# Moving the attention's transfers to SyncE's queue, unit by unit, and inverting the softmax sums one iteration later

## The chip, the cores and the metric

The program runs on one core of a Trainium2 chip. The core has five engines that run side by side, each with its own instruction stream, and wait for each other on semaphores: TensorE (PE, with its weight loads PEld), VectorE (DVE), ScalarE (ACT), GpSimd (POOL) and SyncE (SP). DMA transfers are issued by an engine's stream; here SP, ACT and POOL issue them. The metric is the device time of one execution in microseconds (us).

## What is computed

Two layers on x of shape 8 x 256 x 128. Only layer 0 is touched. It normalizes x and adds two branches to it: an attention with 16 heads of width 64, and a mixture of experts (one shared expert, and 6 picked of 64 small ones for each of the 2048 tokens).

```python
xn = layernorm(x)
q, k, v = heads(xn @ w_q), heads(xn @ w_k), heads(xn @ w_v)
# 4 local heads: buckets of 4 tokens, each with its neighbours
local = softmax(bucket(q) . around(k)) @ around(v)
# 12 sink heads: each bucket sees itself and a mix of all buckets
R = softmax(relu(concat(sum(q), sum(k)) @ sort_w))
sink = softmax(bucket(q) . concat(R @ k, k) * dh ** -0.5) @ concat(R @ v, v)
x = x + concat(local, sink) @ w_out + b_out
x = x + shared_expert(xn) + sum(weight[i] * expert[pick[i]](xn) for i in range(6))
```

Layer 1 is a latent attention and a second, sorted mixture of experts.

## The kernel before

Layer 0 runs as blocks one after the other, and each block ends when all five engines have ended their part of it: `layer_norm`, `route` (which tile of which expert each token goes to, and loads ahead), `bucket_mix` (the matrices R, stored to `mix_dram`), `shared_expert`, and `attention_and_picked`. Meanwhile POOL sends the token rows to their experts' tiles in DRAM: 96 indirect DMAs (`send_rows`, line 347), 30 in `bucket_mix`, 12 in `shared_expert`, 54 in `attention_and_picked`.

`attention_and_picked` takes the batches in four pairs (`bp`). Each pair is first projected by its `chunk_work`: 34 pieces of PE work, each with one copy out of PSUM by ACT or DVE (`take`). `v` pieces write the values `vb`; `k` pieces write keys; `turn` and `kmix` make the mixed keys; `vmix` pieces write the mixed values over `vb`. The values then go through DRAM: `store_own` stores `vb` (one DMA to `vloc`, eight to `vrows`) as soon as the v pieces are out, `store_mixed` stores it again (eight) after the last vmix, and `load_values` loads for each group of four units what PE weighs with (one DMA from `vrows`, two from `vloc`). A copy of vmix waits until all own stores have landed (`own_stored`); a copy of the next pair's v waits until all mixed ones have (`r_stored`).

The attention proper is a loop over 64 units (a unit is half the heads of 64 rows of either batch; 16 units a pair). In iteration n every engine runs its own list: PE `scores`, `turn(n - 3)`, `weigh`, `project_out`; DVE `shift(n)` (mask and row maximum), `invert`, copies; ACT `exp(n)` with the sums of its rows, copies. `invert` takes the reciprocal of the sums; the product with it is POOL's (`by_pool`, units 5 to 38) or DVE's. The pieces of the next pair are spread over the first 14 units of the current one. In units 5 to 37 the 40 steps of the picked experts are spread over the units in the same way (`xt` turn rows, `up`, `ht`, `dn`). All this is written out by hand in `plan`, one list of pieces a unit, that all engines follow, each piece through one of three PSUM banks.

SP's stream follows the same plan: for each step four expert loads (`load_expert`, three buffers, each with a register load of the expert's number ahead of it), one load of rows (`load_rows`, two buffers) and one store of sums. Before its loop it waits until all 96 sends have landed (`scattered`). From unit 40 on POOL gathers the experts' sums back (96 indirect DMAs, line 996, four a unit) into 16 buffers, and DVE adds them (`add_fetched`), each buffer being free for the next gather after that (`summed`).

The attention's own transfers stand in ACT's stream: all of the prologue's ahead of the loop, and `moves(n - 1)` in the loop, which issues them in the iteration after their last piece:

```python
                if 0 < n <= UNITS:
                    moves(n - 1)
```

The lines that matter: 749 expert loads, 785 v pieces, 814 `up`, 906 and 911 the stores, 920 and 922 the value loads, 950 exp, 996 gathers, 1002 scaling of wq and 1003 the memset that gives `prepared`, 1009 the product on POOL, 1038 and 1040 `shift`, 1044 `invert`, 1054 `add_fetched`.

Of the kernel before, what the change touches and what calls it, by code (L numbers as in the profile page):

```python
# [6 lines left out]
P = 128  # L7
# [343 lines left out]
def bucket_mix(nc, xnT, ident, w_q, w_kv, sort_w, mix_dram, send):  # L351
# [7 lines left out]
    with ExitStack() as ctx:  # L359
# [33 lines left out]
        @block.gpsimd  # L393
        def _(pool):
            send(pool, range(0, 30))
# [77 lines left out]
def shared_expert(nc, xnT, res, weights, send):  # L473

    with ExitStack() as ctx:
        s = Space(nc, ctx, "shared")
        w = [s.sb(n, [P, P]) for n in ("gate", "up", "down")]
        hid = [s.sb(f"hid{k}", [P, CH]) for k in range(2)]
        ps_g, ps_u, ps_y = ([s.psum(f"{n}{k}", [P, CH]) for k in range(2)] for n in "guy")
        loaded, up_done, silu_done, hid_ready, down_done, added = (s.sem(n) for n in ("loaded", "up_done", "silu_done", "hid_ready", "down_done", "added"))  # L480
        block = ctx.enter_context(nc.Block())

        @block.sync
        def _(sp):
            for dst, src in zip(w, weights):
                sp.dma_start(dst[:], src).then_inc(loaded, 16)
# [6 lines left out]
        def _(pe):  # L493
# [8 lines left out]
            pe.wait_ge(loaded, 48)  # L502
# [33 lines left out]
def attention_and_picked(nc, xnT, xn, res, ident, masks, mix_dram, vloc, vrows, wq, wk, wv, wo, bo, row, weight, owner, picked, xs, ys, moved, send):  # L536
# [16 lines left out]
    def chunk_work(bp):  # L553
# [40 lines left out]
    order = [w for part in plan for w in part]  # L594
    at = {w: i for i, w in enumerate(order)}
# [14 lines left out]
    with ExitStack() as ctx:  # L610
# [122 lines left out]

        @block.sync
        def _(sp):
# [18 lines left out]

            for g in range(3):
                load_expert(g)
            sp.wait_ge(scattered, 16 * NT * K)
            load_rows(0)
            load_rows(1)
            for n in range(UNITS):  # L760
                for w in plan[n + 1]:
                    if w[0] == "xt" and w[1] + 2 < GROUPS:
                        load_rows(w[1] + 2)
                    if w[0] == "dn" and w[2] == 1:
                        if w[1] + 3 < GROUPS:
                            load_expert(w[1] + 3)
                        store_sums(w[1])

        @block.tensor
        def _(pe):  # L770
# [122 lines left out]
        def _(act):  # L893
            vloc_v = vloc.rearrange("(b r) e -> b r e", r=PT + 2 * HALO)
            rows_v = vrows.rearrange("(g a r) e -> g a r e", a=2, r=64)

            def load_mix(bp):
                if bp:
                    wait_piece(act, ("kmix", bp - 1, SP_ - 1))
                act.dma_start(mixp[:], mix_dram[bp]).then_inc(mixp_loaded, 16)  # L900

            def store_own(bp):
                wait_outs(act, ("v", bp, W - 1, 1))
                act.dma_start(vloc_v[bp, HALO:HALO + PT].rearrange("(u t) e -> u t e", t=W), vb[:, :, 0:LW]).then_inc(own_stored, 16)
                for g in range(GR):
                    act.dma_start(rows_v[bp * GR + g, 0].rearrange("(u t) e -> u t e", t=W), vb[16 * g:16 * g + 16, :, LW:]).then_inc(own_stored, 16)

            def store_mixed(bp):
                wait_outs(act, ("vmix", bp, SP_ - 1))
                for g in range(GR):  # L910
                    act.dma_start(rows_v[bp * GR + g, 1].rearrange("(u t) e -> u t e", t=W), vb[16 * g:16 * g + 16, :, LW:]).then_inc(r_stored, 16)

            def load_values(p):
                bp, g = divmod(2 * p, GR)
                if g == 0:
                    act.wait_ge(own_stored, 16 * (GR + 1) * (bp + 1))
                    act.wait_ge(r_stored, 16 * GR * (bp + 1))
                if p >= 2:
                    act.wait_ge(pv_done, 2 * p - 2)
                act.dma_start(v2s[p % 2][:], vrows.rearrange("(g r) e -> r g e", r=P)[:, 2 * p:2 * p + 2]).then_inc(v_loaded[p % 2], 16)  # L920
                for i in range(2):
                    act.dma_start(v2l[p % 2][:, i, :], vloc_v[bp, 64 * (g + i):64 * (g + i) + P]).then_inc(v_loaded[p % 2], 16)

            def moves(n):
                for w in plan[n + 1]:
                    if w[0] == "v" and w[2:] == (W - 1, 1):
                        store_own(w[1])
                    if w[0] == "vmix" and w[2] == SP_ - 1:
                        store_mixed(w[1])
                    if w[0] == "kmix" and w[2] == SP_ - 1 and w[1] + 1 < BP:  # L930
                        load_mix(w[1] + 1)
                if n % 4 == 2 and n >= 6 and (n + 2) // 4 < UNITS // 4:
                    load_values((n + 2) // 4)

# [25 lines left out]
            load_mix(0)  # L960
            act.wait_ge(prepared, 1)
            for bp in range(BP):
# [907 lines left out]
```

## Time and profile before

| | us |
|---|---|
| median of 3 runs | 1172.77 (1170.64 to 1173.68) |
| the profiled execution | 1170.39 |
| its span, first to last instruction | 1168.6 |
| PE, DVE, ACT, POOL busy in it | 833.9, 584.6, 420.4, 286.3 |
| routing ends, `bucket_mix` begins | 90 |
| `shared_expert` begins | 155 |
| `attention_and_picked` begins | 173 |
| unit 0 begins (mask) | 223 |
| layer 1 begins | 752 |

The span is counted from the first instruction; the execution is 1.8 us longer. A profile line gives the start, the duration, the engine, the source line, the operation with what it writes and reads, and in brackets how long the engine had been idle and what released it. "issue" in brackets means that it waited for nothing that the profile shows, a DMA instruction in its own stream included. ACTq and SPq are DMA instructions in the streams of ACT and SP.

### The profile page before, as it was taken

The page shows a single profiled execution, that of the slowest core. Times are in us where ns is not written, and L with a number is a line of the kernel's source. Part 1 is how long each engine was busy: PE and PEld are TensorE (multiplying, and loading weights), DVE is VectorE, ACT ScalarE, POOL GpSimd, SP SyncE. Part 2 cuts the span into 40 slices and gives each one's busy share as a digit, 9 for nine tenths or more (in the row PEclk, how much of TensorE's full clock was granted, in tenths as well). Part 3 has the DMA queues.
Part 4 walks back from the last instruction along what each step waited for, and adds up shares of the span by engine and source line. Part 5 has one row for each costly group of instructions (what it writes and reads, how often), then busy time and mean ns, then how long its engine had stood idle before and what let it go on. Part 6 is the DMA issues. An engine that isn't in the chain of part 4 may idle for free. (4 is left out here: it accounts for less than half of the span.)

```text
span 1168.6 us, 20683 instructions
## 1 busy us (share of the span) xinstructions
PE 833.9 (71%) x6848; PEld 643.7 (55%) x6849; DVE 584.6 (50%) x1379; ACT 420.4 (36%) x1162; POOL 286.3 (24%) x294
## 2 busy tenths in 40 slices
PE   1205656767969979989695656368999999961980
PEld 1203433546757758767574555335777777751980
DVE  4795541353534535545364666444555555571441
ACT  1003321244535535445343444233444444420340
POOL 0007347730101101111056777000000000006344
PEclk9556877978989989989897888777999999975895
DMA  2913227454566575676625242150000000001112
GB/s 64 405 65 108 72 84 194 109 164 112 185 196 209 160 204 184 184 208 190 171 83 136 82 123 87 38 211 0 2 0 0 0 0 0 1 1 54 47 46 72
DMA packets 87603, 124.14 MB, mean 106 GB/s; under 512 B 17752, under 2 KB 61408, under 8 KB 85984
## 3 DMA queue, kind: packets, MB, share of 16 engines
q1 hardware_dynamic: 56864, 70.38, 18.4%
q10 hardware_dynamic: 23488, 38.02, 11.8%
q0 software_dynamic: 7168, 14.69, 4.3%
q8 instruction: 45, 0.74, 0.3%
q14 instruction: 38, 0.31, 0.1%
HBM read 72.45 MB, written 50.59 MB: 105 GB/s over the span
## 5 line engine op out<-in xcount | busy, mean ns | idle before, releaser
L347 POOL DMA_INDIRECT xs<-ln_xn,l_row x96 | 93.4, 973 | 120.4 <-POOLq L172 64.5
L950 ACT ACTIVATE attn_sm<-attn_sm,attn_neg 128x128 f32<-128x128 f32 x256 | 99.4, 391 | 51.5 <-DVE attn_neg L1040 51.4
L1009 POOL TENSOR_TENSOR attn_sm<-attn_sm,attn_rc 128x512 f32<-128x512 f32 x34 | 35.3, 1039 | 315.4 <-DVE attn_rc L1044 315.4
L996 POOL DMA_INDIRECT ln_xn<-ys,l_row x96 | 94.9, 988 | 36.4 <-issue 23.9
L1499 POOL DMA_INDIRECT xs<-all_xn,all_slot x16 | 15.7, 978 | 290.7 <-DVE all_xn L1549 286.2
L1336 ACT ACTIVATE mla_prob<-mla_ps_s 128x768 f32<-128x768 f32 x64 | 51.9, 811 | 78.1 <-PE mla_ps_s L1256 78.1
L1269 PE MATMUL mla_ps_o<-mla_prob,mla_vpad 128*128 128x256 f32 x256 | 77.5, 385 | 0.0
L823 PE MATMUL attn_ps_a<-attn_we,attn_hT 64*128 64x128 f32 x320 | 51.9, 309 | 23.2 <-ACT attn_xT L670 16.8
L823 PEld LDWEIGHTS attn_ps_a<-attn_we,attn_hT 64*128 64x128 f32 x320 | 38.3, 196 | 41.3 <-ACT attn_xT L670 18.7
L1038 DVE TENSOR_TENSOR attn_sm<-attn_ps_s,l_masks 128x512 f32<-128x512 f32 x64 | 43.8, 684 | 30.4 <-PE attn_ps_s L840 30.4
L1377 DVE TENSOR_REDUCE mla_neg<-mla_ps_s 128x2 f32<-128x256 f32 x64 | 27.2, 425 | 60.3 <-PE mla_ps_s L1238 59.7
L814 PE MATMUL attn_ps_a<-attn_we,attn_xT 128*128 128x128 f32 x320 | 46.0, 288 | 13.3 <-ACT attn_xT L670 8.2
L1270 PEld LDWEIGHTS mla_ps_o<-mla_prob,mla_vpad 128*128 128x128 f32 x256 | 49.2, 192 | 6.9
L1044 DVE RECIPROCAL attn_rc<-attn_tot 128x4 f32<-128x4 f32 x64 | 11.4, 177 | 82.8 <-ACT attn_sm L950 81.9
L814 PEld LDWEIGHTS attn_ps_a<-attn_we,attn_xT 128*128 128x128 f32 x320 | 40.6, 197 | 21.7 <-ACT attn_xT L670 8.4
L785 PE MATMUL attn_ps_a<-l_wv,all_xnT 128*128 128x512 f32 x64 | 38.2, 711 | 19.0 <-ACT attn_vb L679 12.7
L1270 PE MATMUL mla_ps_o<-mla_prob,mla_vpad 128*128 128x128 f32 x256 | 49.7, 276 | 0.0
L950 ACT ACTIVATION_READ_ACCUMULATOR attn_sm<-attn_sm,attn_neg 128x1 f32 x256 | 48.3, 189 | 0.0
L1025 DVE SCALAR_TENSOR_TENSOR attn_hid<-attn_th,attn_ps_a 128x256 f32<-128x256 f32 x40 | 16.9, 421 | 60.2 <-ACT attn_th L942 51.2
L848 PE MATMUL attn_ps_t<-all_ident,attn_sm 128*128 128x128 f32 x256 | 44.0, 299 | 3.8 <-ACT attn_pt L732 3.8
L863 PE MATMUL attn_ps_v<-attn_pt,attn_v2s 128*64 128x64 f32 x768 | 33.2, 245 | 18.4 <-ACT attn_pt L732 17.3
L1040 DVE TENSOR_REDUCE attn_neg<-attn_sm 128x4 f32<-128x512 f32 x64 | 43.9, 686 | 2.2
(323 smaller groups left out, 2041.0 us busy)
## 6 DMA issues: line engine op xcount, KB each, us to landing
attn_we<-in_picked SPq DMA_DIRECT2D x160, 128.0 KB, 2.3
vrows<-attn_vb ACTq DMA_DIRECT2D x64, 192.0 KB, 4.6
attn_v2s<-vrows ACTq DMA_DIRECT2D x16, 768.0 KB, 4.6
xs<-route_zeros SPq DMA_DIRECT2D x10, 1024.0 KB, 16.0
attn_xg<-xs SPq DMA_DIRECT2D x40, 256.0 KB, 3.4
ys<-attn_yg SPq DMA_DIRECT2D x40, 256.0 KB, 2.4
all_pack<-in_pack SPq DMA_DIRECT2D x1, 4120.0 KB
attn_v2l<-vloc ACTq DMA_DIRECT2D x32, 128.0 KB, 5.0
```

The lines of the kernel that those rows point to most:

```text
L347: pool.indirect_dma_start(out=xs, out_offset=bass.IndirectOffsetOnAxis(ap=row[:, q:q + 1], axis=0), in_=xn[:, q // PICKS, :], in_offset=No ...
L785: last = nc.tensor.matmul(flat, x.rearrange("d (m t) -> d t m", t=W)[:, j, :], wv[:, what[3] * CH:(what[3] + 1) * CH], start=True, stop=True)
L814: last = nc.tensor.matmul(bank[:, t, :], xT[bp % 2][:, t, :], we[bp % 3][:, t, 0:2 * FF], start=True, stop=True)
L823: last = nc.tensor.matmul(bank[:, q, :], hT[bp % 2][rows, q, :], we[bp % 3][rows, 2 * q + j, 2 * FF:], start=True, stop=True)
L848: last = nc.tensor.transpose(ps_t[:, j, :], sm[n % 4][:, j, :], ident[:])
L950: last = nc.scalar.activation(sm[n % 4][:, j, :], sm[n % 4][:, j, :], ACT.Exp, bias=neg[n % 4][:, j:j + 1], accum_out=tot[n % 4][:, j:j + 1])
L996: pool.indirect_dma_start(out=back[:, q % NT, :], out_offset=None, in_=ys, in_offset=bass.IndirectOffsetOnAxis(ap=row[:, n * K + k:n * K + ...
L1038: nc.vector.tensor_tensor(sm[n % 4][:], ps_s[n % 2][:], masks[:, kind], ALU.add).then_inc(masked, 1)
L1040: nc.vector.tensor_reduce(neg[n % 4][:], sm[n % 4][:], AX_X, ALU.max, negate=True).then_inc(max_ready, 1)
L1269: nc.tensor.matmul(ps_o[:, 0:T], vpad[:, 0, h, :], prob[u % 2][:, i, 0:T], start=first, stop=False, skip_group_check=True)
L1270: last = nc.tensor.matmul(ps_o[:, P:T], vpad[:, 1, h, :], prob[u % 2][:, i, T:T + P], start=False, stop=final, skip_group_check=True)
L1336: done(nc.scalar.activation(prob[u % 2][:], ps_s[u % 2][:, :, 0:3 * P], ACT.Exp, scale=SC), "exp_done")
```

## The change

Five things. The shared expert's weights are loaded by `route`'s loads ahead instead of at the start of `shared_expert`. The scaling of the sink heads' part of wq goes from POOL's start of `attention_and_picked` to its start of `bucket_mix`; PE and DVE no longer wait for `prepared` ahead of the first pieces (PE does after them). All of the attention's transfers go from ACT's stream to SP's: the first pair's ahead of SP's loop, with the expert loads of the first three steps between its own and its mixed stores; in the loop, `moves(sp, n)` at the head of SP's iteration issues three stores in each of the three units after their last piece, and `load_values` of a group one iteration after its buffer is free. In `chunk_work` of the later pairs the vmix pieces come later. DVE inverts the sums of unit n - 1 in iteration n, and ACT copies a turned unit (units 40 and on) ahead of exp instead of behind it.

```diff
-def bucket_mix(nc, xnT, ident, w_q, w_kv, sort_w, mix_dram, send):
+def bucket_mix(nc, xnT, ident, w_q, w_kv, sort_w, mix_dram, wq, send):
...
         @block.gpsimd
         def _(pool):
+            nc.gpsimd.tensor_scalar(wq[:, 4 * DH:], wq[:, 4 * DH:], DH ** -0.5, None, ALU.mult)
             send(pool, range(0, 30))
...
-def shared_expert(nc, xnT, res, weights, send):
+def shared_expert(nc, xnT, res, w, send):
...
-        @block.sync
-        def _(sp):
-            for dst, src in zip(w, weights):
-                sp.dma_start(dst[:], src).then_inc(loaded, 16)
...
-            pe.wait_ge(loaded, 48)
...
-            work += [("k", 2), ("k", 3), ("turn", 0), ("k", 4), ("turn", 1), ("kmix", 0), ("vmix", 0), ("k", 5), ("turn", 2), ("kmix", 1), ("vmix", 1),
-                     ("k", 6), ("vmix", 2), ("turn", 3), ("kmix", 2), ("vmix", 3), ("k", 7), ("vmix", 4), ("turn", 4), ("kmix", 3), ("vmix", 5),
-                     ("k", 0), ("turn", 5), ("kmix", 4), ("k", 1), ("kmix", 5)]
+            work += [("k", 2), ("k", 3), ("turn", 0), ("k", 4), ("turn", 1), ("kmix", 0), ("k", 5), ("turn", 2), ("kmix", 1), ("k", 6), ("turn", 3), ("kmix", 2),
+                     ("vmix", 0), ("vmix", 1), ("k", 7), ("vmix", 2), ("turn", 4), ("vmix", 3), ("kmix", 3), ("vmix", 4), ("k", 0), ("vmix", 5),
+                     ("turn", 5), ("kmix", 4), ("k", 1), ("kmix", 5)]
...
+    unit_of = {w: n - 1 for n, part in enumerate(plan) for w in part}
...
+        def load_mix(eng, bp):
+            if bp:
+                wait_piece(eng, ("kmix", bp - 1, SP_ - 1))
+                wait_piece(eng, ("vmix", bp - 1, SP_ - 1))
+            eng.dma_start(mixp[:], mix_dram[bp]).then_inc(mixp_loaded, 16)
+
+        def store_own(eng, bp, some):
+            wait_outs(eng, ("v", bp, W - 1, 1))
+            for g in some:
...
+        def store_mixed(eng, bp, some):
+            wait_outs(eng, ("vmix", bp, SP_ - 1))
+            for g in some:
+                eng.dma_start(rows_v[bp * GR + g, 1].rearrange("(u t) e -> u t e", t=W), vb[16 * g:16 * g + 16, :, LW:]).then_inc(r_stored, 16)
+
+        def load_values(eng, p):
+            bp, g = divmod(2 * p, GR)
+            if g == 0:
+                eng.wait_ge(own_stored, 16 * (GR + 1) * (bp + 1))
+                eng.wait_ge(r_stored, 16 * GR * (bp + 1))
+            if p >= 2:
+                eng.wait_ge(pv_done, 2 * p - 2)
+            eng.dma_start(v2s[p % 2][:], vrows.rearrange("(g r) e -> r g e", r=P)[:, 2 * p:2 * p + 2]).then_inc(v_loaded[p % 2], 16)
+            for i in range(2):
+                eng.dma_start(v2l[p % 2][:, i, :], vloc_v[bp, 64 * (g + i):64 * (g + i) + P]).then_inc(v_loaded[p % 2], 16)
+
+        def moves(eng, n):
+            for bp in range(1, BP):
+                later = n - unit_of[("v", bp, W - 1, 1)] - 1
+                if 0 <= later < 3:
+                    store_own(eng, bp, range(3 * later, 3 * later + 3))
+                later = n - unit_of[("vmix", bp, SP_ - 1)] - 1
+                if 0 <= later < 3:
+                    store_mixed(eng, bp, range(3 * later, min(3 * later + 3, GR)))
+                if bp + 1 < BP and n == unit_of[("kmix", bp, SP_ - 1)] + 1:
+                    load_mix(eng, bp + 1)
+            if n % 4 == 3 and n >= 7 and (n + 1) // 4 < UNITS // 4:
+                load_values(eng, (n + 1) // 4)
...
+            load_mix(sp, 0)
+            sp.wait_ge(prepared, 1)
+            for bp in range(BP):
+                sp.dma_start(vloc_v[bp, 0:HALO], zero[:]).then_inc(pads_stored, 16)
+                sp.dma_start(vloc_v[bp, HALO + PT:], zero[:]).then_inc(pads_stored, 16)
+            store_own(sp, 0, range(GR + 1))
             for g in range(3):
                 load_expert(g)
+            store_mixed(sp, 0, range(GR))
+            sp.wait_ge(pads_stored, 16 * 2 * BP)
+            load_mix(sp, 1)
+            load_values(sp, 0)
+            load_values(sp, 1)
             sp.wait_ge(scattered, 16 * NT * K)
             load_rows(0)
             load_rows(1)
             for n in range(UNITS):
+                moves(sp, n)
                 for w in plan[n + 1]:
...
-            pe.wait_ge(prepared, 1)
             for w in plan[0]:
                 piece(w)
+            pe.wait_ge(prepared, 1)
...
                 pieces_out(now[:len(now) // 2])
+                if n >= LAG and turned_by_act(n - LAG):
+                    take_turned(act, nc.scalar.copy, n - LAG)
                 if n < UNITS:
                     exp(n)
-                if 0 < n <= UNITS:
-                    moves(n - 1)
-                if n >= LAG and turned_by_act(n - LAG):
-                    take_turned(act, nc.scalar.copy, n - LAG)
...
-            nc.gpsimd.tensor_scalar(wq[:, LW:], wq[:, LW:], DH ** -0.5, None, ALU.mult)
             nc.gpsimd.memset(zero[:], 0.0).then_inc(prepared, 1)
...
-            dve.wait_ge(prepared, 1)
             pieces_out(plan[0])
...
-                if n < UNITS:
-                    invert(n)
+                if 0 < n <= UNITS:
+                    invert(n - 1)
...
+            shared = [l0.sb(n, [P, P]) for n in ("sgT", "suT", "sdT")]
...
                   [(wq[:], w["w_q"]), (wk[:], w["w_kv"][:, 0:2 * CH]), (wv[:], w["w_kv"][:, 2 * CH:]), (masks[:], d["masks"]),
+                   *[(t[:], d[n]) for t, n in zip(shared, ("sgT", "suT", "sdT"))],
```

By the plan, the last v piece of pairs 1, 2 and 3 lies in units 3, 19 and 35 before and after; the last vmix piece in units 11, 27 and 43 before, and 12, 28 and 44 after. The mixed stores of pair 1 are so issued in units 13, 14 and 15, and `load_values` for the first group of pair 1 in unit 15 (pair 2: 29, 30, 31 and 31).

## Rows read from the trace of the kernel before

**Rows 1.** Windows, units 5 to 37: PE, PEld, DVE, ACT, POOL, PEclk, DMA, GB/s.

```profile
261.00:596.00 335.00, 285.05 (x2758) 228.85 (x2760) 156.91 (x305) 154.01 (x496) 34.52 (x34) 0.93 0.60 177
```

**Rows 2.** Waits of ACT in layer 0's attention (sum us, times, longest).

```profile
ACT attn_vb L679 <- issue: 28.4, 2, 16.3
...
ACT attn_kb L685 <- issue: 18.4, 2, 10.6
...
ACT attn_xT L670 <- issue: 15.9, 2, 8.7
...
ACT attn_hT L672 <- issue: 15.1, 2, 9.0
...
ACT attn_pt L732 <- issue: 8.1, 3, 7.4
```

**Rows 3.** Line 911, mixed stores: ns min/median/max, first and last start; landing.

```profile
L911 ACTq DMA_DIRECT2D vrows<-attn_vb x32: 562/1112/2122, 221.4 to 632.8; - x32
...
DMA to landing us min/median/max: 3.6/4.5/5.7
```

**Rows 4.** Timeline, POOL's last send in the shared expert (start us, us, what).

```profile
169.74 0.96 POOL L347 DMA_INDIRECT xs<-ln_xn,l_row  x1 [0.31 <-issue]
```

**Rows 5.** One line, POOL's sends: idle before them (us, times).

```profile
  POOLq L359: 27.4, 1
```

**Rows 6.** Timeline of the prologue and units 0 to 4.

```profile
173.36 3.72 POOL L1002 TENSOR_SCALAR l_wq<-l_wq 128x768 f32<-128x768 f32 x1 [0.20 <-issue]
...
177.39 9.93 PE L785 MATMUL attn_ps_a<-l_wv,all_xnT 128*128 128x512 f32 x16 [6.15 <-POOL attn_zero L1003]
...
221.45 8.77 ACTq L911 DMA_DIRECT2D vrows<-attn_vb  x8
...
233.76 0.40 ACTq L920 DMA_DIRECT2D attn_v2s<-vrows  x1
...
238.25 0.58 ACT L679 COPY attn_vb<-attn_ps_a 128x512 f32<-128x512 f32 x1 [16.28 <-issue]
...
247.39 0.81 SPq L742 DMA_DIRECT2D attn_xg<-xs  x2
...
261.67 0.68 DVE L1038 TENSOR_TENSOR attn_sm<-attn_ps_s,l_masks 128x512 f32<-128x512 f32 x1
```

**Rows 7.** One line, expert loads: PE's waits (us, times) and landing.

```profile
  PE attn_ps_a L814: 2.1, 3
...
DMA to landing us min/median/max: 1.9/2.3/5.8
```

**Rows 8.** Timeline: expert loads, their use, POOL's product, late units.

```profile
372.04 3.62 SPq L749 DMA_DIRECT2D attn_we<-in_picked  x4
...
378.84 1.13 PE L814 MATMUL attn_ps_a<-attn_we,attn_xT 128*128 128x128 f32 x8
...
595.77 1.04 POOL L1009 TENSOR_TENSOR attn_sm<-attn_sm,attn_rc 128x512 f32<-128x512 f32 x1 [7.83 <-DVE attn_rc L1044]
...
702.72 0.68 DVE L1038 TENSOR_TENSOR attn_sm<-attn_ps_s,l_masks 128x512 f32<-128x512 f32 x1
...
705.84 0.18 DVE L1044 RECIPROCAL attn_rc<-attn_tot 128x4 f32<-128x4 f32 x1 [1.72 <-ACT attn_sm L950]
...
706.66 1.13 DVE L1054 SCALAR_TENSOR_TENSOR all_res<-ln_xn,l_weight,all_res 128x128 f32<-128x128 f32 x4
...
737.19 2.18 DVE L1054 SCALAR_TENSOR_TENSOR all_res<-ln_xn,l_weight,all_res 128x128 f32<-128x128 f32 x8
...
746.17 0.69 DVE L1076 TENSOR_TENSOR all_res<-all_res,attn_ps_w 128x512 f32<-128x512 f32 x1 [6.80 <-PE attn_ps_w L871]
```

**Rows 9.** One line, POOL's gathers: durations, and idle before them (us, times).

```profile
L996 POOL DMA_INDIRECT ln_xn<-ys,l_row x96: 940/944/1403, 597.0 to 727.2; - x96
...
  issue: 23.9, 79
  DVE all_res L1054: 12.5, 17
```

More of the change, by code:

```diff
@@ L470, in _ @@
                 assert n[0] == STEPS
-def shared_expert(nc, xnT, res, weights, send):
+def shared_expert(nc, xnT, res, w, send):
     with ExitStack() as ctx:
         s = Space(nc, ctx, "shared")
-        w = [s.sb(n, [P, P]) for n in ("gate", "up", "down")]
         hid = [s.sb(f"hid{k}", [P, CH]) for k in range(2)]
         ps_g, ps_u, ps_y = ([s.psum(f"{n}{k}", [P, CH]) for k in range(2)] for n in "guy")
-        loaded, up_done, silu_done, hid_ready, down_done, added = (s.sem(n) for n in ("loaded", "up_done", "silu_done", "hid_ready", "down_done", "added"))
+        up_done, silu_done, hid_ready, down_done, added = (s.sem(n) for n in ("up_done", "silu_done", "hid_ready", "down_done", "added"))
         block = ctx.enter_context(nc.Block())
-        @block.sync
-        def _(sp):
-            for dst, src in zip(w, weights):
-                sp.dma_start(dst[:], src).then_inc(loaded, 16)
         @block.gpsimd
@@ L732, in take_turned @@
             copy(pt[n % 4][:], ps_t[:]).then_inc(pt_out, 1)
+        vloc_v = vloc.rearrange("(b r) e -> b r e", r=PT + 2 * HALO)
+        rows_v = vrows.rearrange("(g a r) e -> g a r e", a=2, r=64)
+        def load_mix(eng, bp):
[6 more added lines that the diff above has]
+            for g in some:
+                if g == GR:
+                    eng.dma_start(vloc_v[bp, HALO:HALO + PT].rearrange("(u t) e -> u t e", t=W), vb[:, :, 0:LW]).then_inc(own_stored, 16)
+                else:
+                    eng.dma_start(rows_v[bp * GR + g, 0].rearrange("(u t) e -> u t e", t=W), vb[16 * g:16 * g + 16, :, LW:]).then_inc(own_stored, 16)
@@ L893, in _ @@
         def _(act):
[L894 to L933, printed above, removed]
             def pieces_out(part):
@@ L958, in take_values @@
                 nc.scalar.copy(oT[:, 4 * k:4 * k + 4, :], ps_v[:]).then_inc(pv_out, 1)
-            load_mix(0)
-            act.wait_ge(prepared, 1)
-            for bp in range(BP):
-                act.dma_start(vloc_v[bp, 0:HALO], zero[:]).then_inc(pads_stored, 16)
-                act.dma_start(vloc_v[bp, HALO + PT:], zero[:]).then_inc(pads_stored, 16)
-            own_done = plan[0].index(("v", 0, W - 1, 1)) + 3
-            pieces_out(plan[0][:own_done])
-            store_own(0)
-            pieces_out(plan[0][own_done:])
-            store_mixed(0)
-            act.wait_ge(pads_stored, 16 * 2 * BP)
-            load_mix(1)
-            load_values(0)
-            load_values(1)
+            pieces_out(plan[0])
             for n in range(UNITS + LAG):
@@ L1809, in send @@
                 send_rows(pool, xn, xs0, row, moved[0], places)
-            bucket_mix(nc, xnT, ident, w["w_q"], w["w_kv"], w["sort_w"], mix_dram, send)
-            shared_expert(nc, xnT, res, (d["sgT"], d["suT"], d["sdT"]), send)
+            bucket_mix(nc, xnT, ident, w["w_q"], w["w_kv"], w["sort_w"], mix_dram, wq, send)
+            shared_expert(nc, xnT, res, shared, send)
             attention_and_picked(nc, xnT, xn, res, ident, masks, mix_dram, vloc, vrows, wq, wk, wv, wo, bo, row, weight, owner, d["picked"], xs0, ys0, moved, send)
```

## Prediction

> **What bounds the kernel now.** I read the page's table of 40 slices first, then the profiled windows of layer 0's attention, then the list of waits of ScalarE (ACT), then the lines that those waits name, and last the order of time around the prologue and the last gathers. Layer 1 (from 752 us on) is not touched and I carry it over as it is.
>
> In the stretch in which units 5 to 37 run beside the picked experts, TensorE (PE) is busy 285 of 335 us at a mean granted clock of 0.93 of 2.4 GHz [rows 1]: PE bounds it, but with some 50 us of holes. What the holes are stands in the list of ACT's waits [rows 2]: its idle times put down to "issue" are 28.4, 18.4, 15.9, 15.1 and 8.1 us, with single ones of 7 to 16. There ACT holds copies that PE waits for, and it is in its own DMA instructions: a store of vb takes 0.56 to 2.12 us to issue, 1.1 in the median [rows 3], and `store_own` and `store_mixed` have nine and eight of them in a row. Of the 85.9 us in those five rows, 12.1 are the first copy's wait behind the pads, 26.9 are the two long prologue stalls (10.6 and 16.3), 38.8 lie in units 5 to 37 (the 7.8 left in the kb row, 15.9, 15.1) and 7.4 come after unit 44.
>
> The last part is bound otherwise. From the 40th unit on GpSimd (POOL) issues 96 gathers of 0.944 us, from 597.0 to 728.1 [rows 9], and VectorE (DVE) walks a chain: mask 702.72, inverse 705.84 after 1.72 us of waiting for exp, product, four sums at 706.66, next mask 5 us after the last one [rows 8]. Both run at 5 us a unit. Neither is far ahead of the other, and that decides what the later inverse is worth.
>
> **The change part by part.** Before is the profiled execution: 1170.39 us, of which 1168.6 are the span; it lies 2.4 below the median of the runs shown, 1172.77. My sum is made on the span.
>
> *Loads of the shared expert, scaling of wq, `prepared`.* PE waits at the start of the shared expert until its weights land; now they land during routing. But POOL's twelve sends fill that stage until 170.70 [rows 4], and they stay. In the next block POOL's scaling begins at 173.36 [rows 6], so the stage can shrink by 0 to 2.7 us; I take 1.3. The scaling (3.72 us) moves into `bucket_mix`, where POOL waits 27.4 us at the end [rows 5]: free there, at most 3.7 if that cover were gone. With `prepared` taken out of PE's way, the 6.15 us that PE waits for POOL's memset [rows 6] fall to the 1.5 or so that the change of block costs: 4.6. Together the value pieces start 5.9 earlier and POOL's sends 5.0.
>
> *Prologue stores onto SP.* ACT no longer stops for 10.6 us ahead of the kb copies. PE ends the v pieces at 177.39 + 9.93 = 187.3 [rows 6], and a copy of 1 us more and 5.9 less give 182.4; SP then issues nine stores (10 us) that land 4.5 later, at 197. The copies of vmix wait for that. They end at 221.4 before [rows 6]; less 5.9 and 10.6 is 205, with the wait I take 207.5, a gain of 14. SP's twelve expert loads lie between its two groups of stores: four take 3.62 us [rows 8], twelve 11 to 13, so SP is free at 205, just in time. From the first mixed store (221.45) to the first value load, which waits for the last store, are 12.3 us; these stay: 219.8. The first copy of the next v no longer stands behind the value loads (238.25 against 233.76 [rows 6]), so unit 0 goes on 18 us earlier. Units 0 to 4 take 23.4 us (238.25 to 261.67), which leads to 243.4. There a new limit comes first: unit 5 begins with expert rows, and SP loads these when the last send has landed, 247.39 [rows 6] less 5.0 = 242.4, plus 0.4 of issue and a landing that is 2.3 for an expert load [rows 7] and more for rows of twice the size: 245 to 247. **Unit 5 starts 14.7 earlier** than its 261.67, not 18 (12 to 18).
>
> *Loop stores onto SP, units 5 to 37.* The 33 units take nearly all of the 335 us of [rows 1], 10 us each. The 38.8 us of ACT's stalls go. A mean of 0.93 over 335 us is 47 us at the lower of the two levels (1.2 GHz), which I put into and behind the stalls; what PE's work loses by it is between 0 and 23 us, I take 5, since the idle of PE covers most. So **43.8** (38.8 to 55).
>
> What it costs is paid on SP. A set of four expert loads takes 3.62 us [rows 8] and lands in 2.3 [rows 7], and there are three buffers, so that a set is asked for about two steps before use. The set issued at 372.04 is used at 378.84, 6.8 us later [rows 8]: 0.9 us to spare. PE waits for these loads only 2.1 us in all [rows 7]. SP spends about 4.4 us a step on it (3.62 and two single loads or stores of 0.4), 42 steps in 33 units, so 5.6 us a unit, of the (335 - 44) / 33 = 8.8 that a unit takes without stalls. Three more stores at 0.6 to 1.1 are 1.7 to 3.4 us: in most units they fit in the rest (2 us lost in all, 0 to 6). In units 14 and 30 they precede a set with little to spare: 1.5 each (0 to 2.5). **Units 15 and 31 get a new wait**: `moves` stores the last two vrows, and in the same unit `load_values` for the next pair of batches waits on `r_stored` until they have landed; behind it on SP stand the expert loads of that unit. Two stores 1.2 to 2.2, landing 3.6 to 5.7, three value loads 1.0 to 2.2, one row load 0.4: 6.2 to 10.5 us. Less the 1 to 2 us that SP waits there anyhow and 0.9 to spare, PE stands 3 to 9 us in the next `up`; I take 6.5, twice 13, and 3 for the clock after. Sum on SP: 2 + 3 + 13 + 3 = **21** (5 to 40). Moving vmix later in the plan only gives the spread own stores time to land; its order costs nothing as long as they do, which they have two units for.
>
> Unit 38 thus starts 14.7 + 43.8 - 21 = 37.5 earlier.
>
> *Inverse one iteration later.* In the PE-bound units it takes waits out of DVE that PE hardly feels: 0 to 5, I take 0. At unit 38 it costs something: POOL's gathers come after its product of unit 38 (595.77 [rows 8]), and that inverse now follows the next mask, maximum and two copies: 3 us (0 to 5). First gather: 597.0 - 37.5 + 3 = 562.5. In the last units the DVE chain falls from 5 us to its own work, 0.68 for the mask, as much for the maximum and the product, 0.18 and 1.13 [rows 8], 3.4 in all; but POOL's 96 gathers remain, at 0.944 and 23.9 / 79 = 0.30 between them [rows 9]: 119.4 at the least, and 123.7 as now without the 12.5 - 17 x 0.30 = 7.4 us in which POOL waited for DVE behind the last ACT stall. I take 123: POOL ends at 685.5, and it, not DVE, sets the pace. Before, 18.7 us pass from POOL's end (728.1) to the end of the last sum (746.86), as DVE is two units behind (eight sums in a row at 737.19 [rows 8]); now DVE waits for POOL, the last product comes about when the last gather is issued, and one turn, one weighing and one projection follow: 5 us (3 to 9.6). *Transposed weights first*: ACT's copy of a turned unit goes ahead of exp while ACT waited for the maximum anyway: nothing, and without it 0.6 a unit, off the path that POOL sets.
>
> End of attention: 685.5 + 5 = 690.5 against 746.86, **56.4 less**. Span 1112.2, execution **1114**.
>
> A row says that the issue of a store is 1.1 us and stops its engine [rows 3]. The Trainium skill (DMA: Bandwidth & Descriptors, section Issuing engines are not separate DMA queues) says that issuing from another engine saves only the sequencer's time and that this is usually small beside the transfer; by it the loop stores would give nearly nothing, and the time would be that of the first rival. The trace speaks against "small" here: 38.8 us of it are on ACT.
>
> **Rivals.** (1) *SP pays what ACT paid*: late expert loads give back the whole 43.8 instead of 21. For it: 0.9 us to spare. Against: SP has 3 us a unit free. Gain 56.4 - 22.8 = 34: 1137. (2) *The new waits are covered*: the sets of units 15 and 31 are asked for early enough; SP costs 2: 1095. (3) *POOL does not bind*: 24 units at 3.4 instead of 5.1: 41 more, 1073; the gathers' rows speak against it. (4) *Slower*: all expert loads share one queue with stores and value loads, and each of the 37 sets lands late. At the longest landing seen, 5.8 [rows 7], a set is 5.8 - 2.3 - 0.9 = 2.6 late, 37 sets 96 us in place of my 21: 1189. It decides from 2.1 us beyond the spare on every set; the median of 2.3 beside ACT's stores speaks against it. The Trainium skill (the same page, section Queues, rings and completion order) says that each issuing queue has one ring on each DMA engine, consumed in order, with the engine going round between queues; by it, expert loads that ran beside ACT's stores now stand behind them, which is this rival's mechanism. No row of before has both on one queue.
>
> **How the numbers follow.** Forecast 0.47 (its own range 1100 to 1128), rival 1 0.20, rival 2 0.22, rival 3 0.03, rival 4 0.05, no change 0.03. The range 1088 to 1142 takes in the first three. About 0.3%, 3.5 us, is what a measurement here can tell: faster 0.92, same 0.03, slower 0.05.
>
> **What would show it.** ACT without "issue" waits of 7 us; the first expert row piece near 247, held by its load; PE waiting for expert loads near units 16 and 32 for some 6 us each; the first gather near 562, gathers at 1.25 to 1.3 us with none waiting for DVE, and the attention ending about 5 us after them. I am wrong if PE waits for loads in most units, or if the gathers wait for DVE again.

## The result, and the profile after

The changed kernel takes **1124.1 us** (median of 4 runs, 1122.1 to 1125.3) against 1173.2 of before beside it: a ratio of 0.9583, 95% interval 0.956 to 0.9606. The forecast was 1114, range 1088 to 1142. The profiled execution took 1123.04, span 1121.2, where the forecast had a span of 1112.2: 47.4 gained of 56.4.

The window from the mask of unit 5 to that of unit 39, units 5 to 38, which are also those of [rows 1] (us, PE, PEld, DVE, ACT, POOL, the mean granted clock of PE as a share of 2.4 GHz, called PEclk, DMA share, GB/s):

```profile
239.00:564.00 325.00, 284.52 (x2752) 231.18 (x2748) 155.91 (x306) 153.43 (x495) 38.12 (x37) 0.94 0.64 185
```

PE does the same work in it, and the holes shrank by only 10 us, from 50 to 40. What they are stands in the list of PE's waits (sum, times, longest), where expert loads had 2.1 [rows 7]:

```profile
PE attn_ps_a L868 <- DMA attn_we<-in_picked: 23.5, 9, 5.9
...
PE attn_ps_a L863 <- DMA attn_xg<-xs: 8.4, 1, 8.4
```

The five waits of ACT in [rows 2], 85.9 us in sum, are gone; the longest single wait that is left is for the landing of the mixed stores, in unit 0:

```profile
ACT attn_vb L674 <- DMA vrows<-attn_vb: 15.5, 1, 15.5
```

The start of the attention in order of time, as [rows 4, 6] (start us, us, what, idle before it):

```profile
155.88 0.97 POOL L347 DMA_INDIRECT xs<-ln_xn,l_row  x1 [25.06 <-SPq L476]
...
172.95 2.07 PE L839 MATMUL attn_ps_a<-l_wv,all_xnT 128*128 128x512 f32 x2 [4.71 <-PEq L476]
...
174.07 2.02 POOL L347 DMA_INDIRECT xs<-ln_xn,l_row  x1 [0.25 <-issue]
...
182.65 9.88 SPq L744 DMA_DIRECT2D vrows<-attn_vb  x8
...
208.73 9.49 SPq L749 DMA_DIRECT2D vrows<-attn_vb  x8
...
222.25 0.39 SPq L758 DMA_DIRECT2D attn_v2s<-vrows  x1
...
244.96 0.79 SPq L784 DMA_DIRECT2D attn_xg<-xs  x2
...
247.69 1.09 PE L863 MATMUL attn_ps_a<-all_ident,attn_xg 128*128 128x128 f32 x4 [8.44 <-DMA attn_xg<-xs]
```

The first expert piece runs 13.2 us earlier than before (260.87). PE had been ready for it 8.4 us before its rows landed. Then the queue of SP around units 14 and 15, with two rows of PE:

```profile
329.00 3.66 SPq L791 DMA_DIRECT2D attn_we<-in_picked  x4
...
331.46 0.71 PE L877 MATMUL attn_ps_a<-attn_we,attn_hT 64*128 64x128 f32 x4
...
333.22 2.65 SPq L749 DMA_DIRECT2D vrows<-attn_vb  x3
335.97 1.01 SPq L736 DMA_DIRECT2D attn_mixp<-mix  x1
337.02 0.84 SPq L784 DMA_DIRECT2D attn_xg<-xs  x1
338.65 3.65 SPq L791 DMA_DIRECT2D attn_we<-in_picked  x4
...
342.87 1.23 SPq L749 DMA_DIRECT2D vrows<-attn_vb  x2
...
344.69 2.05 PE L868 MATMUL attn_ps_a<-attn_we,attn_xT 128*128 128x128 f32 x8 [5.92 <-DMA attn_we<-in_picked]
...
347.79 0.39 SPq L758 DMA_DIRECT2D attn_v2s<-vrows  x1
```

The buffer of the set issued at 338.65 was free at 332.17, when PE ended the `dn` pieces that read it. Three stores, a load of the mixing weights and one of rows came first, and PE stood 5.92 us. In the windows with such places PEclk is lower (43 us each, columns as above; the one without late sets, from 431, has 1.00):

```profile
345.00:388.00 43.00, 40.73 (x364) 32.95 (x363) 19.40 (x40) 19.36 (x61) 4.16 (x4) 0.93 0.62 193
388.00:431.00 43.00, 37.53 (x343) 30.11 (x340) 18.84 (x38) 18.93 (x60) 4.17 (x4) 0.88 0.69 198
431.00:474.00 43.00, 41.62 (x422) 34.34 (x423) 23.14 (x46) 23.45 (x75) 5.21 (x5) 1.00 0.56 171
474.00:517.00 43.00, 32.41 (x321) 26.49 (x318) 17.65 (x35) 16.73 (x57) 4.16 (x4) 0.88 0.68 203
```

Last the gathers and the end, as [rows 8, 9]: the line of the gathers first, then rows in order of time.

```profile
L994 POOL DMA_INDIRECT ln_xn<-ys,l_row x96: 941/947/1428, 568.8 to 690.2; - x96
...
  DVE all_res L1051: 29.8, 17
```

```profile
567.57 1.04 POOL L1006 TENSOR_TENSOR attn_sm<-attn_sm,attn_rc 128x512 f32<-128x512 f32 x1 [3.81 <-DVE attn_rc L1041]
568.76 1.01 POOL L994 DMA_INDIRECT ln_xn<-ys,l_row  x1 [0.15 <-issue]
...
682.42 2.05 PE L925 MATMUL attn_ps_w<-l_wo,attn_oT 128*128 128x128 f32 x16 [1.91 <-ACT attn_oT L971]
...
690.19 0.95 POOL L994 DMA_INDIRECT ln_xn<-ys,l_row  x1 [0.30 <-issue]
...
694.72 3.78 PE L925 MATMUL attn_ps_w<-l_wo,attn_oT 128*128 128x128 f32 x16 [0.69 <-ACT attn_oT L971]
698.59 0.69 DVE L1072 TENSOR_TENSOR all_res<-all_res,attn_ps_w 128x512 f32<-128x512 f32 x1 [4.66 <-PE attn_ps_w L925]
```

In the first, "29.8" is DVE waiting for gathers. The attention ends at 699.28 against 746.86: 47.6 earlier, which is all of the gain.

### The profile page after: what moved, and what is told of

Its sections match the earlier page's. It is cut to its first block and busy times, and to the rows that moved or that the text cites. A ratio compares the mean times of both kernels' runs of the same rounds, so it can differ in the third digit from the quotient of the medians.

```text
span 1121.2 us, 20696 instructions
## 1 busy us (share of the span) xinstructions
PE 829.9 (74%) x6848; PEld 644.6 (57%) x6849; DVE 582.2 (52%) x1379; ACT 419.5 (37%) x1162; POOL 285.4 (25%) x294
## 5 line engine op out<-in xcount | busy, mean ns | idle before, releaser
L1495 POOL DMA_INDIRECT xs<-all_xn,all_slot x16 | 15.9, 992 | 290.8 <-DVE all_xn L1545 286.2
L868 PE MATMUL attn_ps_a<-attn_we,attn_xT 128*128 128x128 f32 x320 | 48.8, 300 | 25.4 <-DMA attn_we<-in_picked 23.5
L1035 DVE TENSOR_TENSOR attn_sm<-attn_ps_s,l_masks 128x512 f32<-128x512 f32 x64 | 43.8, 685 | 35.8 <-PE attn_ps_s L894 35.8
L868 PEld LDWEIGHTS attn_ps_a<-attn_we,attn_xT 128*128 128x128 f32 x320 | 43.0, 207 | 33.1 <-issue 27.7
L1329 ACT CAST mla_q<-mla_ps_q 128x256 fp32r<-128x256 f32 x64 | 23.8, 372 | 58.6 <-PE mla_ps_q L1240 58.6
L925 PE MATMUL attn_ps_w<-l_wo,attn_oT 128*128 128x128 f32 x256 | 38.3, 312 | 9.3 <-ACT attn_oT L971 9.3
```

Of the source, the lines that this page charges most:

```text
L868: last = nc.tensor.matmul(bank[:, t, :], xT[bp % 2][:, t, :], we[bp % 3][:, t, 0:2 * FF], start=True, stop=True)
L925: last = nc.tensor.matmul(ps_w[:, p % 4, :], oT[:, h, :], wo[:, h, :], start=(h == 0), stop=(h == HP - 1))
L1035: nc.vector.tensor_tensor(sm[n % 4][:], ps_s[n % 2][:], masks[:, kind], ALU.add).then_inc(masked, 1)
```

## Experiments

Each edit is made on the changed kernel, but for `few_on_act`. Ratios are to the kernel before, run beside it; the changed kernel's is 0.9583 (0.9560 to 0.9606). Gains in the text are differences of the medians; by the ratios they come out up to 2 us larger or smaller.

| run | us | ratio (95%) |
|---|---|---|
| values_behind | 1116.7 | 0.9536 (0.9511 to 0.9561) |
| moves_behind | 1125.0 | 0.9600 (0.9578 to 0.9622) |
| few_stores | 1105.9 | 0.9413 (0.9381 to 0.9445) |
| pool_stores | 1135.3 | 0.9661 (0.9624 to 0.9698) |
| few_on_act | 1128.2 | 0.9618 (0.9571 to 0.9665) |
| old_vmix | 1137.9 | 0.9682 (0.9665 to 0.9698) |
| no_late | 1131.4 | 0.9658 (0.9628 to 0.9689) |
| half_gathers | 1091.5 | 0.9312 (0.9288 to 0.9336) |
| hand37 | 1117.4 | 0.9511 (0.9489 to 0.9533) |
| last34 | 1119.7 | 0.9527 (0.9498 to 0.9557) |
| best_a | 1102.6 | 0.9394 (0.9358 to 0.9430) |
| best_b | 1088.7 | 0.9271 (0.9233 to 0.9308) |

**What SP costs: the wait for landed stores, or the queue itself?** Two runs change only the order on SP.

```diff
 # values_behind: the last lines of moves go behind the unit's loop over plan[n + 1]
-            if n % 4 == 3 and n >= 7 and (n + 1) // 4 < UNITS // 4:
-                load_values(eng, (n + 1) // 4)
+                if n % 4 == 3 and n >= 7 and (n + 1) // 4 < UNITS // 4:
+                    load_values(sp, (n + 1) // 4)
 # moves_behind: all of moves behind that loop
-                moves(sp, n)
                 for w in plan[n + 1]:
...
+                moves(sp, n)
```

> The changed kernel with one edit on SyncE's queue: the value loads of a unit are issued behind that unit's expert loads, rows and sums, not ahead of them. Theory 1, the forecast's new wait (the value loads of units 15 and 31 stand until the mixed stores have landed, 3.4 to 4.5 us, and the expert loads stand behind them): the waits of TensorE for the sets behind these two places (1.6, 0.7 and 3.8 us in the trace of the changed kernel) go, with what follows them in clock 6 to 9 us: 1115 to 1118. Rival, SyncE is simply full there (three stores take 2.7 us of issue, a set of expert loads 3.65 and 0.75 to read its owners): what is loaded first only makes the next thing late, 0 to 3 us: 1121 to 1124.

> The changed kernel with all that was moved onto SyncE (own stores, mixed stores, loads of the mixing weights, value loads) issued behind the unit's expert loads, rows and sums. Theory 2, the cost on SyncE is the order of issue: sets of expert loads start 5 to 12 us after their buffer is free in eight places, and land 1.9 us after the last issue everywhere. Then the 23.5 us in which TensorE waits for expert loads fall below 6, and 18 to 24 us are gained: 1100 to 1106. Rival, the transfers themselves are late because stores and expert loads share a queue: the landings grow beyond 1.9 us and less than 6 us are gained: 1118 to 1124. A third: SyncE is full, and the stores become late for the copies that wait for them: 3 to 10 us gained, with waits of ScalarE and VectorE for own or mixed stores.

`values_behind` gained what theory 1 said (7.4 us; 5.5 by the ratios, and unit 38 starts 7.0 earlier). SP's wait for landed mixed stores was 10.5 in three places (units 15, 31 and 47). One of 3.7 is left, that of unit 47, where no expert load stands behind it.

```profile
SPq L757 <- DMA vrows<-attn_vb: 3.7, 1, 3.7
```

PE still waits 20.4 for expert loads, 6.1 of them in unit 15: that one comes from the stores ahead, not from the landing. `moves_behind` gained nothing, so putting the expert loads first is not the remedy. It shows the third theory's mechanism, without the 3 to 10 us that this theory gave it. PE's waits for expert loads stay at 20.6, and ACT's copies of the next pair's v now wait for the mixed stores, 28.2 in place of 15.5:

```profile
ACT attn_vb L674 <- DMA vrows<-attn_vb: 28.2, 3, 15.8
```

**Fewer DMAs, or another queue.** `few_stores` keeps the bytes and cuts the number.

```diff
-        rows_v = vrows.rearrange("(g a r) e -> g a r e", a=2, r=64)
+        rows_v = vrows.rearrange("(b a g r) e -> b a (g r) e", b=BP, a=2, r=64)
+        vals_v = vrows.rearrange("(b a g r) e -> b a r g e", b=BP, a=2, r=64)
...
-            for g in some:
-                eng.dma_start(rows_v[bp * GR + g, 1]..., vb[16 * g:16 * g + 16, :, LW:])...
+            if 0 in some:
+                eng.dma_start(rows_v[bp, 1]..., vb[:, :, LW:])...
```

> The changed kernel with the rows in DRAM laid out as all own rows of a pair of batches, then all mixed rows, so that one DMA of 128 partitions stores what eight of 16 partitions did (17 stores a pair become 3), and each load of values becomes two DMAs of 64 partitions in place of one. The same bytes. Theory 1, the issue time on SyncE is the cost: a store of 16 partitions takes 0.6 to 1.1 us, the one of 128 partitions 1.2 to 1.5, so some 12 us of issue a pair go; the waits of TensorE for expert loads fall from 23.5 to 2 to 6, and with the clock behind them 18 to 24 us are gained: 1100 to 1106. Rival, the bytes ahead of the expert loads on the one queue are the cost: a store of 1.5 MB stands whole ahead of a set and lands later than 4 us, and the sets land later than the 1.9 us after issue that they take now: 0 to 6 us gained or lost, 1118 to 1130.

It gained 18.2. Units 6 to 37 take 284 us in place of 301, PE's waits for expert loads fall to 14.4, and PE's busy time in these units from 269.7 to 261.3 as the clock stays up:

```profile
260.00:544.00 284.00, 261.29 (x2614) 211.65 (x2612) 145.97 (x289) 144.72 (x468) 33.26 (x32) 0.99 0.66 200
```

```profile
L750 SPq DMA_DIRECT2D vrows<-attn_vb x4: 549/563/582, 205.4 to 575.5; - x4
...
DMA to landing us min/median/max: 6.0/6.7/6.8
```

The store of 1.5 MB is issued in 0.56 us, less than the median one of 192 KB in the changed kernel (0.77), and lands at 6.7. So eight small stores cost more than one large one of the same bytes: unit 38 starts 15.9 us earlier. The edit changes the number of DMAs and the partitions of each together, and which of the two counts was not tried. The rival is not empty: the set right behind such a store takes 5 us to issue in place of 3.65 (`329.10` below), and 14.4 of waits stay.

```profile
325.02 0.57 SPq L750 DMA_DIRECT2D vrows<-attn_vb  x1
...
329.10 4.97 SPq L793 DMA_DIRECT2D attn_we<-in_picked  x4
```

The start of unit 5's mask moved 11.6 us forward and unit 6 not at all (0.8 later), as PE waits for the first expert rows there. The rows do bind the prologue.

```profile
PE attn_ps_a L865 <- DMA attn_xg<-xs: 21.1, 1, 21.1
```

```diff
 # pool_stores: in GpSimd's loop, ahead of the product of unit n
+                for m in range(n - 1 if n == FIRST else n, n + 1):
+                    stores(pool, m)     # store_own and store_mixed of moves
```

> The changed kernel with the own and mixed stores of the second to fourth pair of batches issued by GpSimd, which idles 290 us in the stretch beside the experts, on its own queue, ahead of its product of the unit; SyncE keeps loads, expert rows and sums. Theory 1, SyncE's issue time is the cost: TensorE's waits for expert loads fall below 6, 15 to 22 us gained: 1102 to 1109. Rival: a store on GpSimd holds it for longer than the 1 us that it takes on SyncE, or lands late, so that products or copies of mixed values become late; some of it or all is given back: 1112 to 1130.

Slower by 11, beyond the rival's range too, and not because a store holds POOL: it does so for 0.53 us only. The stores of unit 31 stood behind POOL's product of unit 30, whose inverse now comes an iteration later. SP stood 11.0 us ahead of its value loads until they had landed, the expert loads stood behind these, and PE waited 10.2 us in this one place:

```profile
498.83 1.04 POOL L1017 TENSOR_TENSOR attn_sm<-attn_sm,attn_rc 128x512 f32<-128x512 f32 x1 [10.57 <-DVE attn_rc L1052]
499.82 1.03 POOL L755 DMA_DIRECT2D vrows<-attn_vb  x2
...
512.39 2.04 PE L877 MATMUL attn_ps_a<-attn_we,attn_xT 128*128 128x128 f32 x8 [10.18 <-DMA attn_we<-in_picked]
```

Elsewhere the set issued on time at 394.51 still reached PE 3.2 late, 4.8 after its last DMA was issued, with POOL's three stores beside it. In this place another queue did not take the bytes out of the way.

`few_on_act` is the kernel before with the same layout, its stores left on ACT.

> The kernel before the change, its stores and value loads left on ScalarE's queue, with one edit: the layout in DRAM by which one DMA stores what eight did (17 stores a pair become 3; each load of values is two DMAs in place of one). If the number of DMAs that an engine issues is the cost, ScalarE's stalls of 7 to 16 us (8 or 9 stores of 1.1 us) shrink to 1 to 3 each: 31 us in the loop, 5 to 7 at unit 45, and at the start as much as the wait for the expert rows (SyncE loads them at 247 here) lets through, 10 to 17; in all 42 to 52: 1121 to 1132, as good as the whole change without moving anything to SyncE. Rival: the stalls are in truth the landings that the copies of the mixed values wait for, which one large store does not shorten: 15 to 25 gained, 1148 to 1158.

46 us gained. That is 4 less than the whole change, a difference inside the two intervals. The lines of kb and xT in [rows 2] are gone, that of vb, all of it in the prologue, stays at 23.6 in place of 28.4, and of hT and pt there stay

```profile
ACT attn_pt L732 <- issue: 4.5, 5, 1.0
...
ACT attn_hT L672 <- issue: 1.0, 1, 1.0
```

This run also bears on the 14.4 us that stay in `few_stores`. Here no store of vb and no value load stands in SP's stream, and PE still waits as long for expert loads, where the kernel before had 2.1:

```profile
PE attn_ps_a L814 <- DMA attn_we<-in_picked: 15.1, 7, 3.9
```

The longest is in unit 32. The set was issued 1.1 us after its buffer came free, while ACT issued its value loads (493.26 to 495.67), and it landed 6.7 us after its last DMA was issued:

```profile
492.08 3.62 SPq L749 DMA_DIRECT2D attn_we<-in_picked  x4
...
502.49 2.04 PE L814 MATMUL attn_ps_a<-attn_we,attn_xT 128*128 128x128 f32 x8 [3.89 <-DMA attn_we<-in_picked]
```

So a part of PE's waits for loads is there whichever of the two queues holds the attention's transfers, once ACT's long stalls are gone.

```diff
 # old_vmix, for bp >= 1
-            ... ("turn", 3), ("kmix", 2), ("vmix", 0), ("vmix", 1), ("k", 7), ...
+            ... ("kmix", 0), ("vmix", 0), ("k", 5), ("turn", 2), ("kmix", 1), ("vmix", 1), ...
```

> The changed kernel with the old order of pieces for the second to fourth pair of batches: the first vmix comes in units 6, 22 and 38 in place of 8, 24 and 40, the last in 11, 27 and 43 in place of 12, 28 and 44. The forecast said that the new order gives the spread own stores time to land. Then the first copy of vmix in the old order waits for the own stores of the same unit (three, 2.7 us of issue and some 4.4 to land): 2 to 5 us in each of three units, less 0 to 2 at units 15 and 31, where the mixed stores have landed earlier: 1127 to 1137, with waits of ScalarE or VectorE for own stores in the list. Rival: the order of these pieces is worth nothing, or the earlier mixed stores give as much as is lost: 1120 to 1126.

13.8 us slower. The copies of vmix wait for own stores, 5.0, 10.5 and 6.1 us in three units:

```profile
DVE attn_vb L683 <- DMA vloc<-attn_vb: 21.5, 3, 10.5
```

**The last part.**

```diff
 # no_late                                   # half_gathers
-                if 0 < n <= UNITS:
-                    invert(n - 1)
+                if n < UNITS:
+                    invert(n)
 # (and take_turned behind exp again)
...
-                    fetch(q, n)
+                    if q % 2 == 0:
+                        fetch(q, n)
                                              # (and DVE waits for half as many)
```

> The changed kernel with the sums inverted in their own iteration again and the transposed weights taken behind exp again, as before the change. By the forecast the later inverse takes DVE's waits out of the last part (96 gathers from first to end 122 instead of 131 us, of which 2 to 5 belong to a stall of ScalarE that does not come back) and leaves a shorter drain, and costs 3 us at the first gather: without it 8 to 12 us more, 1132 to 1136, with gathers that wait for DVE and a drain of 15 to 19 us. Rival: the last part is set by GpSimd's issue of the gathers either way, and the later inverse gives 0 to 3 us: 1124 to 1127.

> The changed kernel with every second gather of the picked experts' rows left out (48 of 96; the weighted sums then add what lies in the buffer). Leaves work out. If GpSimd's issue sets the pace of the last part (four gathers of 0.947 us and 0.30 between them, 5.0 us a unit), the units now go at TensorE's pace, 89.5 us busy over 24 units is 3.7, with its holes 4.0 to 4.4: 15 to 25 us less, 1099 to 1109. If VectorE's chain sets it as well, the units stay near 5 us and less than 5 us are gained: 1119 to 1124.

Without the later inverse, and with ACT's copy behind exp again, 7.3 us more. The gathers take as long (566.4 to 689.2) and don't wait for DVE, against what I had expected of them; DVE's chain is back at 5 us a unit with 1.72 of waiting for exp, as in [rows 8], which is just POOL's pace, and it ends two units behind: 18.6 us after POOL in place of 8.1.

```profile
697.47 0.18 DVE L1041 RECIPROCAL attn_rc<-attn_tot 128x4 f32<-128x4 f32 x1 [1.72 <-ACT attn_sm L963]
697.68 0.69 DVE L1045 TENSOR_TENSOR attn_sm<-attn_sm,attn_rc 128x512 f32<-128x512 f32 x1
698.29 2.18 DVE L1051 SCALAR_TENSOR_TENSOR all_res<-ln_xn,l_weight,all_res 128x128 f32<-128x128 f32 x8
```

With half of the gathers, whose rows the sums then lack, 32.7 us go, more than the 15 to 25 expected: most of the late units then take 3.18 us (3.34 in the mean of the last 16), and POOL waits for DVE.

```profile
L994 POOL DMA_INDIRECT ln_xn<-ys,l_row x48: 940/948/1144, 566.8 to 648.0; - x48
...
  DVE all_res L1052: 25.7, 20
```

POOL's issue of gathers sets the pace of the last part.

```diff
 # hand37
-            return FIRST <= n < FETCH - 1
+            return FIRST <= n < FETCH - 3
 # last34
-    FIRST, LAST = 5, 38
-    FETCH = 40
+    FIRST, LAST = 5, 34
+    FETCH = 36
```

> The changed kernel with the products of units 37 and 38 on VectorE, so that GpSimd's last product ahead of its gathers is that of unit 36. In the trace of the changed kernel the last sums are issued at 559.7 and land near 562, while the first gather waits for the product of unit 38 until 568.8. If GpSimd's 96 gathers set the end (two runs say so: half of them less gave 33 us, and without the later inverse the gathers took 121.9 us as with it), the gathers start when the last sums have landed, 562 to 564, and 4 to 6 us are gained: 1118 to 1120. If VectorE's two more products cost as much, nothing: 1123 to 1125.

> The changed kernel with the picked experts beside units 5 to 33 in place of 5 to 37 and the gathers from unit 36 on (four a unit as before). If GpSimd's gathers set the end, starting them earlier by the TensorE work of four units of attention (104 us busy in 24 units, 3.7 to 4.3 each) gives 15 to 17 us, less what SyncE loses with a step of experts in 8.4 instead of 9.4 us a unit, 3 to 8: 1108 to 1116. If TensorE sets both parts together, nothing is gained, 1121 to 1127.

`hand37` gained 6.8: the first gather now waits for the last sums and comes 4.4 us after the mask of unit 38, not 8.8. The other 2.4 are open: the profiled execution, 1112.3, is the fastest of five by 4 us, and in it unit 38 starts 4.7 earlier as well.

```profile
559.59 1.00 POOL L994 DMA_INDIRECT ln_xn<-ys,l_row  x1 [7.88 <-DMA ys<-attn_yg]
```

`last34` gained 4.5, not the 8 to 16 expected: gathers from 550.0 to 672.3, 18.8 earlier, but four units come after them, and the last sum of the attention starts 22.4 us after POOL's end:

```profile
671.33 0.94 POOL L994 DMA_INDIRECT ln_xn<-ys,l_row  x1 [0.30 <-DVE all_res L1051]
...
694.64 0.69 DVE L1072 TENSOR_TENSOR all_res<-all_res,attn_ps_w 128x512 f32<-128x512 f32 x1 [9.09 <-PE attn_ps_w L925]
```

**Together.** `best_a` is `few_stores`, `values_behind` and `hand37`; `best_b` adds `last34` with an even spread, and in it POOL waits for the sums of four units before:

```diff
-            per = -(-NT * K // (UNITS - FETCH))
-            return range((n - FETCH) * per, min((n - FETCH + 1) * per, NT * K))
+            every = [min(i, UNITS - FETCH) * NT * K // (UNITS - FETCH) for i in (n - FETCH, n - FETCH + 1)]
+            return range(*every)
...
+                if n >= FETCH + 4:
+                    pool.wait_ge(summed, gathers(n - 4).stop)
```

> The changed kernel with the three edits that gained by themselves: one store in place of eight (18 us by itself), products of units 37 and 38 on VectorE (6.8), value loads behind the unit's expert loads (7.4 by itself, of which little should be left, as the mixed stores land early now: 0 to 3). If they add up but for that: 1096 to 1101. If the first two meet in the same place: 1102 to 1106.

> As best_a, with the picked experts beside units 5 to 33 and the 96 gathers spread evenly over units 36 to 63 (3 or 4 a unit in place of 4). Ending the experts earlier brought the first gather 18.8 us forward but the end only 4.0, because with four gathers a unit until unit 59 the last four units came after GpSimd's end. Spread evenly, GpSimd ends with the last units: the first gather 14 to 19 us earlier than in best_a, 121 to 123 us of gathers, 8 us behind them: 10 to 16 us less than best_a, 1082 to 1091. If TensorE or SyncE sets the pace of the units 5 to 33 or of the last part, 0 to 6 less: 1092 to 1100.

`best_a` is in its second range. `best_b`, at **1088.7**, is 35 us below the changed kernel: the first gather at 528.6, POOL's end at 655.0, the attention's at 661.0.

## Why the prediction was right, and where it missed

| term of the sum | forecast | measured |
|---|---|---|
| first expert piece earlier | 14.7 | 13.2 |
| ACT's loop stalls | 43.8 | 44.8 |
| SP's new cost | -21 | -26.5 |
| first gather after unit 38 | -3 | -3.3 |
| gathers, first to end (131.1 before) | 8.1 | 8.7 |
| POOL's end to the attention's (18.7 before) | 13.7 | 10.6 |
| sum | 56.3 | 47.5 |

The stalls are 7.0 in unit 5 (the first `up` runs 20.2 us earlier, the first expert piece 13.2) and 37.8 at the starts of units 14, 21, 30 and 38; SP's cost is what then lacks to unit 38, which starts 31.5 earlier (559.94 against 591.46). It is a remainder, and holds all that is not in the other rows.

*Prologue.* The step "the stage can shrink by 0 to 2.7 us; I take 1.3" gave nothing: POOL's sends begin there at 155.88, before at 155.74. So the v pieces came 4.4 earlier, which is the memset alone (4.6 forecast), and the sends of the attention 3.4, the first of them taking 2.0 us in place of 1.0. SP loaded the first rows at 244.96, not 242.4. The mask of unit 5, which does not wait for the rows, came 22.3 earlier; the forecast's 14.7 stands for the rows. The stores went as forecast (first store 182.65 against 182.4, mixed stores 208.73 against 207.5), and the limit by expert rows holds: `few_stores` made all ahead of them faster and gained nothing there.

*SP's cost* is the term of the sum that was most mis-sized, by 5.5. The forecast put 19 of 21 at units 14 to 16 and 30 to 32 and "2 us lost in all" into the rest. Measured by how much earlier each unit's mask starts than before, 10.2 are lost from unit 14 to 18 and 11.2 from 30 to 34, near the 9.5 each, but 7.6 from 21 to 24 too, where the own stores of pair 2 go out; 2.5 come back between. Nor was the new wait all of it: taking it away gave 7.4 of the 16 that the forecast gave it with its clock. Of the 26.5, 15.9 go when one store takes the place of eight (`few_stores`). The forecast also took SP's stream for the only place of this cost: once ACT is no longer stopped, PE waits 15.1 for expert loads even where SP carries none of the attention's transfers (`few_on_act`). I had also not counted the 0.8 us that SP spends between its load of rows (to 337.86) and the set's first DMA (338.65). A slip without weight: 42 steps are counted, of 40. The gain of 5 by the clock does not show: PEclk is 0.94 over the window, before 0.93.

*The last part* went by its mechanism: POOL bound, the gathers at 122.4 against 123. The later inverse, with ACT's copy ahead of exp, gives nearly all that was won behind POOL's end: it shortens that by 10.5 and costs 2.4 at the first gather (`no_late`: 566.4 against 568.8). The shorter run of gathers is not its doing, as `no_late` has it too. "5 us" behind POOL became 8.1. The clock is 1.7 of that: the granted clock is 0.50 from 688.5 to 698.8, and the last projection takes 3.78 us, where an equal one at 682.42 takes 2.05.

*The order of vmix* only "gives the spread own stores time to land", the forecast said, and put no price on it. It is needed: with the stores spread and the old order, the time is 13.8 higher.

*Rivals.* (1), 1137, and (2), 1095, both missed: SP paid 26.5, between 2 and 43.8. (3) fell with `half_gathers`, which also shows its 3.4 us a unit to be near the truth (3.34) with half of POOL's gathers. (4) fell: expert loads land at 2.2 in the median and 4.6 at most, against 2.3 and 5.8 [rows 7]. By the Trainium skill (DMA: Bandwidth & Descriptors, section Queues, rings and completion order) each issuing queue has one ring per DMA engine that is consumed in order. The stores ahead in it did not make these landings longer here. With the attention's transfers on ACT's queue (`few_on_act`) they are longer, 2.6 and 7.0.

ACT's stores cost 1.1 us of its time each [rows 3], and taking them off gave 44.8. The Trainium skill (the same page, section Issuing engines are not separate DMA queues) says that this is usually small beside the transfer. One issue is a quarter of its landing here, 1.1 of 4.5 us [rows 3], but eight and nine in a row stopped ACT: `few_on_act` gained 46 with the same bytes on the same engine, in fewer DMAs.

## What to carry to other kernels

Before you move a row of DMA instructions to another engine, count them: one DMA over 128 partitions in place of eight over 16 gave nearly as much by itself. The rest of the change then paid 22 us more (`few_stores` against `few_on_act`), 13 of them ahead of unit 38; what the move alone gives of these was not tried. An in-order queue that loads what TensorE needs next is charged for every wait and every instruction put ahead of those loads. Where one engine issues a fixed run of transfers up to the end, its start and what comes after its last are what there is to gain.

## What the runs showed of the hardware

- A DMA's issue time doesn't follow its bytes: 0.55 to 0.61 us for a store of 1.5 MB over 128 partitions (`few_stores`), 0.57 to 1.58 (0.77 in the median) for one of 192 KB over 16 in the rows of mixed stores on SP (the changed kernel).
- A wait of TensorE cost nearly its length again here: with 9.1 us of waits for expert loads less (`few_stores`), the same work of units 6 to 37 took 8.4 us less, at a mean granted clock of 0.99 in place of 0.95.
- Transfers on another engine's queue delay a set of expert loads that was issued on time: PE waited 3.2 us with stores on POOL's queue beside it (`pool_stores`, unit 21), 3.9 with value loads on ACT's (`few_on_act`, unit 32).
